# The first product's bias as an added bfloat16 TensorE product, and GELU read from the bank, in the last stage of a gated two-block network

### What does this kernel compute?

```python
def simple_rms_norm(x, dim):
    rms = jnp.sqrt(jnp.mean(x * x, axis=-1, keepdims=True) + EPS_RMS)
    return x / rms * dim ** (-0.5)

def activation_quant(x):
    scale = 127.0 / jnp.clip(jnp.max(jnp.abs(x), axis=-1, keepdims=True), EPS_Q)
    return jnp.clip(jnp.round(x * scale), -128, 127) / scale

def weight_quant(w):
    return jnp.sign(w) * jnp.mean(jnp.abs(w))

def bit_linear(x, w, b, dim_in):
    x_norm = simple_rms_norm(x, dim_in)
    x_q = activation_quant(x_norm)
    w_q = weight_quant(w)
    return jnp.einsum('bsd,od->bso', x_q, w_q) + b

h = bit_linear(x, w1, b1, DIM)
h = jax.nn.gelu(h, approximate=False)
return bit_linear(h, w2, b2, INNER)     # then x = x + tanh(gate) * this
```

### What was edited?

The bias is split once, at the start of the stage, into three bfloat16 parts, which go out to DRAM and come back as six rows of a tile that is otherwise zero. For each token the inverse of `from_q` is split into three bfloat16 parts too, and written beside the quantised x, so that one more 128-deep product of the two adds bias / from_q to the bank. GELU then reads each bank with `from_q` as its scale and writes `h`. ScalarE's order becomes square x, scale h, GELU, square h, copy x out, copy h out; VectorE's becomes statistics and quantising of x, rounding of h, statistics of h, the finish. The statistics use `xb` first, and `load_x` waits for `x_scaled` besides `xb_done`.

```diff
@@ -1977,7 +1977,11 @@
     with ExitStack() as ctx:
         mem = Alloc(ctx, nc, "f_")
         w1t, w2t, wmean, gain2 = c.w1t, c.w2t, c.wmean, c.gain2
-        b1 = mem.sb("b1", [P, INNER])
+        b1 = mem.sb("b1", [IC, P])
+        b1_left = mem.sb("b1_left", [IC, P])
+        b1_part = [mem.sb(f"b1_part{i}", [IC, P], BF16) for i in range(3)]
+        b1_rows = mem.sb("b1_rows", [P, INNER], BF16)
+        left = mem.sb("left", [P, TT, 2])
         b2 = mem.sb("b2", [P, D])
         b2g = mem.sb("b2g", [P, D])
         magic = mem.sb("magic", [P, 1])
@@ -1994,8 +1998,8 @@
         from_q = [mem.sb(f"from_q{i}", [P, TT]) for i in range(2)]
         xs = mem.sb("xs", [P, TT, D])
         xb = mem.sb("xb", [P, TT, D])
-        xq = mem.sb("xq", [P, TT, D], BF16)
-        xqt = mem.sb("xqt", [P, TT, DC, P], BF16)
+        xq = mem.sb("xq", [P, TT, D + P], BF16)
+        xqt = mem.sb("xqt", [P, TT, DC + 1, P], BF16)
         h = mem.sb("h", [P, TT, INNER])
         hq = mem.sb("hq", [P, TT, INNER], BF16)
         hqt = mem.sb("hqt", [P, TT, IC, P], BF16)
@@ -2006,6 +2010,11 @@
         Y = mem.bank("Y")

         b1_arrived = mem.sem("b1_arrived")
+        b1_split = mem.sem("b1_split")
+        b1_stored = mem.sem("b1_stored")
+        b1_rows_set = mem.sem("b1_rows_set")
+        zeros = mem.sem("zeros")
+        inverse = mem.counter("inverse", 4 * TT)
         b2_arrived = mem.sem("b2_arrived")
         b2g_done = mem.sem("b2g_done")
         passed = mem.sem("passed")
@@ -2015,13 +2024,12 @@
         x_stat = mem.counter("x_stat", 7 * TT)
         x_rinv = mem.counter("x_rinv", TT)
         x_scaled = mem.counter("x_scaled", TT)
-        xq_done = mem.counter("xq_done", TT)
+        xq_done = mem.counter("xq_done", 2 * TT)
         xb_done = mem.counter("xb_done", TT)
         XT_full = mem.counter("XT_full", TT)
         xt_done = mem.counter("xt_done", TT)
         H_full = mem.counter("H_full", 4 * TT)
-        h_done = mem.counter("h_done", 4 * TT)
-        gelu_done = mem.counter("gelu_done", TT)
+        gelu_done = mem.counter("gelu_done", 4 * TT)
         h_sq = mem.counter("h_sq", TT)
         h_stat = mem.counter("h_stat", 7 * TT)
         h_rinv = mem.counter("h_rinv", TT)
@@ -2034,12 +2042,16 @@
         y_stored = [mem.counter(f"y_stored{t}", 16) for t in range(TT)]
         ctx.callback(mem.end)
         block = ctx.enter_context(nc.Block())
+
+        ROWS = (0, 1, 2, 0, 1, 0)
+
         @block.sync
         def _(sp):
             for s in (*x_arrived, *y_stored):
                 s.start(sp)
             def load_x(turn, t):
                 sp.wait_ge(*xb_done.at(turn, t + 1 - TT))
+                sp.wait_ge(*x_scaled.at(turn, t + 1 - TT))
                 sp.dma_start(x[:, t, :], scr.x[2][turn, :, t, :]).then_inc(x_arrived[t].sem, 16)

             def store_y(turn, t):
@@ -2055,7 +2067,14 @@

             load_x(0, 0)
             sp.dma_start(b2[:], io["L1_ffn_b2"].partition_broadcast(P)).then_inc(b2_arrived, 16)
-            sp.dma_start(b1[:], io["L1_ffn_b1"].partition_broadcast(P)).then_inc(b1_arrived, 16)
+            sp.dma_start(b1[:], io["L1_ffn_b1"].rearrange("(o p) -> o p", p=P)).then_inc(b1_arrived, 16)
+            sp.wait_ge(b1_split, 5)
+            for part in range(3):
+                sp.dma_start(scr.bias[part].rearrange("(o p) -> o p", p=P), b1_part[part][:]).then_inc(b1_stored, 16)
+            sp.wait_ge(b1_stored, 3 * 16)
+            sp.wait_ge(zeros, 2)
+            for row, part in enumerate(ROWS):
+                sp.dma_start(b1_rows[row:row + 1, :], scr.bias[part:part + 1, :]).then_inc(b1_rows_set, 16)
             tile_steps(sp, step)
             for s in y_stored:
                 sp.wait_ge(s.sem, 16 * (PAIRS + 1))
@@ -2064,6 +2083,8 @@
         def _(pool):
             x_rinv.start(pool)
             h_rinv.start(pool)
+            pool.memset(b1_rows[:], 0.0).then_inc(zeros, 1)
+            pool.memset(xq[:, :, D:D + P], 0.0).then_inc(zeros, 1)

             def power(which, ready, steps, turn, t):
                 pool.wait_ge(*steps.at(turn, 7 * t + 2))
@@ -2086,20 +2107,21 @@
             keep_awake(pe, Y, c, AWAKE)

             def turn_x(turn, t):
-                pe.wait_ge(*xq_done.at(turn, t + 1))
+                pe.wait_ge(*xq_done.at(turn, 2 * t + 2))
                 pe.wait_ge(*xt_done.at(turn, t))
-                for k in range(DC):
+                for k in range(DC + 1):
                     last = pe.transpose(XT[:, k * P:(k + 1) * P], xq[:, t, k * P:(k + 1) * P], c.ident_bf[:])
                 last.then_inc(XT_full.sem, 1)

             def first_product(turn, t):
                 pe.wait_ge(*xt_done.at(turn, t + 1))
                 for n in range(4):
-                    pe.wait_ge(*h_done.at(turn, 4 * t + n - 3))
+                    own = slice(n * 512, (n + 1) * 512)
+                    pe.wait_ge(*gelu_done.at(turn, 4 * t + n - 3))
                     for k in range(DC):
-                        last = pe.matmul(H[n][:], xqt[:, t, k, :], w1t[:, k, n * 512:(n + 1) * 512],
-                                         start=(k == 0), stop=(k == DC - 1))
-                    last.then_inc(H_full.sem, 1)
+                        pe.matmul(H[n][:], xqt[:, t, k, :], w1t[:, k, own], start=(k == 0), stop=False)
+                    pe.wait_ge(b1_rows_set, 16 * len(ROWS))
+                    pe.matmul(H[n][:], xqt[:, t, DC, :], b1_rows[:, own], start=False, stop=True).then_inc(H_full.sem, 1)

             def turn_h(turn, t):
                 pe.wait_ge(*hq_done.at(turn, t + 1))
@@ -2144,14 +2166,17 @@
             def keep_x(turn, t):
                 act.wait_ge(*XT_full.at(turn, t + 1))
                 act.wait_ge(*H_full.at(turn, 4 * (t + 1 - TT)))
-                act.activation(xqt[:, t, :, :].rearrange("p k q -> p (k q)"), XT[:, 0:D], ACT.Copy).then_inc(xt_done.sem, 1)
+                act.activation(xqt[:, t, :, :].rearrange("p k q -> p (k q)"), XT[:, 0:D + P], ACT.Copy).then_inc(xt_done.sem, 1)

             def gelu(turn, t):
-                act.wait_ge(*h_done.at(turn, 4 * t + 4))
-                act.activation(h[:, t, :], h[:, t, :], ACT.Gelu).then_inc(gelu_done.sem, 1)
+                act.wait_ge(*hq_done.at(turn, t + 1 - TT))
+                for n in range(4):
+                    act.wait_ge(*H_full.at(turn, 4 * t + n + 1))
+                    act.activation(h[:, t, n * 512:(n + 1) * 512], H[n][:], ACT.Gelu,
+                                   scale=from_q[0][:, t:t + 1]).then_inc(gelu_done.sem, 1)

             def square_h(turn, t):
-                act.wait_ge(*gelu_done.at(turn, t + 1))
+                act.wait_ge(*gelu_done.at(turn, 4 * t + 4))
                 act.wait_ge(*h_stat.at(turn, 7 * (t - TT) + 2))
                 act.wait_ge(*h_sq.at(turn, t))
                 act.activation(junk[1][:], h[:, t, :], ACT.Square, accum_out=ss[1][:, t:t + 1]).then_inc(h_sq.sem, 1)
@@ -2177,10 +2202,10 @@
                     scale_h(*a)
                 for a in back(1):
                     gelu(*a)
+                for a in back(1):
+                    square_h(*a)
                 for a in back(0):
                     keep_x(*a)
-                for a in back(1):
-                    square_h(*a)
                 for a in back(2):
                     keep_h(*a)

@@ -2189,10 +2214,11 @@

         @block.vector
         def _(dve):
-            for s in (x_stat, x_scaled, xq_done, xb_done, h_done, h_stat, hq_done, y_done):
+            for s in (x_stat, x_scaled, xq_done, xb_done, inverse, h_stat, hq_done, y_done):
                 s.start(dve)
             dve.memset(magic[:], MAGIC).then_inc(magic_set, 1)

+            dve.wait_ge(zeros, 2)
             dve.wait_ge(b2_arrived, 16)
             dve.tensor_scalar(b2g[:], b2[:], c.gates[:, 3:4], None, ALU.mult).then_inc(b2g_done, 1)
             dve.wait_ge(b2g_done, 1)
@@ -2226,22 +2252,44 @@
                 dve.tensor_scalar(ve[0][:, col], ss[0][:, col], 1.0 / D, EPS_RMS, ALU.mult, ALU.add).then_inc(x_stat.sem, 1)

             def quantise_x(turn, t):
+                dve.tensor_tensor(xb[:, t, :], x[:, t, :], b2g[:], ALU.add).then_inc(xb_done.sem, 1)
                 factors(turn, t, 0, x_stat, x_rinv, D, wmean[:, 0:1])
                 dve.wait_ge(*x_stat.at(turn, 7 * t + 7))
                 dve.tensor_scalar(xs[:, t, :], x[:, t, :], to_q[0][:, t:t + 1], MAGIC, ALU.mult,
                                   ALU.add).then_inc(x_scaled.sem, 1)
-                dve.tensor_tensor(xb[:, t, :], x[:, t, :], b2g[:], ALU.add).then_inc(xb_done.sem, 1)
+                inverse_parts(turn, t)
                 dve.wait_ge(*x_scaled.at(turn, t + 1))
                 dve.wait_ge(*XT_full.at(turn, t + 1 - TT))
-                dve.tensor_scalar(xq[:, t, :], xs[:, t, :], -MAGIC, 127.0, ALU.add, ALU.min).then_inc(xq_done.sem, 1)
-
-            def bias(turn, t):
+                dve.tensor_scalar(xq[:, t, 0:D], xs[:, t, :], -MAGIC, 127.0, ALU.add, ALU.min).then_inc(xq_done.sem, 1)
+
```

(47 more changed lines are left out.)

### Where does the old version spend its time?

One profiled execution on the slowest core, in us unless ns is written; L12 is line 12 of the kernel. 1 busy time (PEld: TensorE's weight loads), 2 busy tenths in 40 slices (PEclk: granted clock), 3 DMA queues, 4 the chain that ended last, 5 costly groups with the idle time before them and its releaser, 6 DMA issues. The chain is left out here.

```text
span 2278.0 us, 33248 instructions
## 1 busy us (share of the span) xinstructions
PE 1998.4 (88%) x10738; PEld 1529.4 (67%) x10738; DVE 1402.0 (62%) x2379; ACT 1065.5 (47%) x2545; POOL 418.1 (18%) x502
## 2 busy tenths in 40 slices
PE   6999479999989999969997999999599979996877
PEld 5878357777767767748886777878478856663433
DVE  6787266666666666654225655554534258885887
ACT  3333156666656666643114312112224248885776
POOL 1111044444444444420000000000000002221000
PEclk9999789999999999999998999999799989997899
DMA  5666663232323230016424211221584222321111
GB/s 210 240 239 249 219 176 96 81 82 77 84 76 102 56 102 20 28 57 231 156 93 157 72 57 37 74 56 36 178 294 155 73 90 94 111 66 65 43 41 42
DMA packets 192221, 251.41 MB, mean 110 GB/s; under 512 B 11473, under 2 KB 143697, under 8 KB 181713
## 3 DMA queue, kind: packets, MB, share of 16 engines
q1 hardware_dynamic: 192080, 249.67, 33.5%
HBM read 153.16 MB, written 96.47 MB: 110 GB/s over the span
## 5 line engine op out<-in xcount | busy, mean ns | idle before, releaser
L930 ACT ACTIVATE at_prob<-at_S,at_bias,at_rq 128x384 f32<-128x384 f32 (+1 forms) x256 | 184.3, 731 | 165.6 <-DVE at_bias L1016 159.4
L1027 DVE TENSOR_TENSOR at_pt_lo<-at_PT,at_pt_hi 128x512 fp32r<-128x512 f32 x224 | 148.9, 689 | 92.5 <-ACT at_pt_hi L937 92.5
L798 POOL TENSOR_SCALAR at_prob<-at_prob,at_rsum 128x384 f32<-128x384 f32 (+1 forms) x256 | 161.1, 642 | 174.5 <-DVE at_rsum L1022 174.4
L857 PE MATMUL at_PT<-c_ident,at_prob 128*128 128x128 f32 x896 | 127.8, 277 | 44.5 <-DVE at_pt_lo L1027 44.5
L1444 ACT ACTIVATE gu_silu<-gu_G 128x512 f32<-128x512 f32 x64 | 38.3, 598 | 269.9 <-PE gu_G L103 260.8
L937 ACT ACTIVATE at_pt_hi<-at_PT 128x512 fp32r<-128x512 f32 x224 | 128.0, 604 | 52.9 <-PE at_PT L857 52.9
L1007 DVE TENSOR_REDUCE at_nmax<-at_S 128x1 f32<-128x384 f32 (+1 forms) x256 | 147.7, 616 | 4.6 <-PE at_S L850 4.1
L857 PEld LDWEIGHTS at_PT<-c_ident,at_prob 128*128 128x128 f32 x896 | 97.7, 140 | 76.0 <-DVE at_pt_lo L1027 71.6
L1477 DVE TENSOR_TENSOR gu_h<-gu_silu,gu_U 128x512 f32<-128x512 f32 x64 | 44.0, 688 | 154.5 <-PE gu_U L103 109.6
L846 PE MATMUL at_S<-at_k_hi,at_q_hi 128*128 128x384 f32 (+1 forms) x256 | 112.8, 441 | 16.8 <-DVE at_q_lo L1032 13.4
L789 POOL TENSOR_TENSOR at_rq<-at_qv,c_minus_half 128x4 f32<-128x4 f32 x64 | 65.2, 1019 | 287.9 <-DVE at_qv L1002 287.9
(11 more groups left out here) (259 smaller groups left out, 5652.5 us busy)
## 6 DMA issues: line engine op xcount, KB each, us to landing
wide<-at_ot SPq DMA_DIRECT2D x64, 256.0 KB, 2.8
wide<-gu_h SPq DMA_DIRECT2D x64, 256.0 KB, 3.2
o_a<-wide SPq DMA_DIRECT2D x14, 1024.0 KB, 4.9
d_a<-wide SPq DMA_DIRECT2D x14, 1024.0 KB, 4.8
keys_hi<-kv_kt_hi SPq DMA_DIRECT2D x8, 1024.0 KB, 4.0
keys_lo<-kv_kt_lo SPq DMA_DIRECT2D x8, 1024.0 KB, 6.0
values_hi<-kv_v_hi SPq DMA_DIRECT2D x8, 1024.0 KB, 8.0
values_lo<-kv_v_lo SPq DMA_DIRECT2D x8, 1024.0 KB, 9.6
```

What stands on the lines that cost most here:

```text
L798: pool.tensor_scalar(prob[u % 2][:, h, 0:n], prob[u % 2][:, h, 0:n], rsum[:, s:s + 1], 1.0, ALU.mult, ALU.mult).then_inc(normed.sem, 1)
L857: last = pe.transpose(bank_of("p", u, kb)[:, h * P:(h + 1) * P], prob[u % 2][:, h, kb * P:(kb + 1) * P], c.ident[:])
L930: act.activation(prob[u % 2][:, h, 0:n], S[h][:, 0:n], ACT.Exp, bias=bias[:, s:s + 1], scale=rq[u % 4][:, h:h + 1], accum_out=sums[:, s:s ...
L1027: dve.tensor_tensor(pt_lo[f % 4][:], bank_of("p", u, kb)[:], pt_hi[f % 4][:].bitcast(F32), ALU.subtract).then_inc(pt_done.sem, 1)
```

### How long did it take before?

| what | value |
|---|---|
| median of 3 runs | 2278.67 us (2277.96 to 2279.81) |
| the profiled execution's own time | 2279.74 us |
| its span in the trace | 2278.0 us |
| TensorE busy | 1998.4 us, 88% of the span |
| VectorE busy | 1402.0 us, 62% |
| ScalarE busy | 1065.5 us, 47% |
| mean granted TensorE clock | 0.957 of 2.4 GHz |
| last stage, from its first load to the end | 2071.49 to 2278.0 us of the span |

### Did it help?

New time over old: 0.9873, so faster.

| | before | changed |
|---|---|---|
| median | 2278.32 us (2277.71 to 2279.81) | 2249.72 us (2247.69 to 2251.34) |
| ratio, with its 95% interval | 1 | 0.9873 (0.9856 to 0.9890) |
| span of the profiled execution | 2278.0 us | 2247.9 us |

The change makes the kernel 28.6 us faster.

What follows compares the result with a forecast made beforehand. The prediction took VectorE to set the pace before, and three engines waiting on each other to give 10.3 us a step afterwards. Its terms, -21 + 5 - 1.5 = -17.5 us, gave 2261 us, range 2250 to 2273.

Steps and rivals of the forecast that it cites:

- Faster, by the steady steps: Last stage: 15 steps at about 10.3 us instead of 11.7 us give back 21 us; chance of faster 0.87.
- VectorE sets the pace, it is idle for under 1 us of a step, so it needs about 10.0 us afterwards: Last stage, 11.54 us between bias groups: VectorE loses 2.73 us of bias, gains 1.0 us of single-column operations.
- the 11.7 us named later: Mean step of the last stage before the change, from which the forecast took its gain of 1.4 us a step.
- Three engines at 9.6 to 10.0 us wait on each other, 10.3 us: Last stage's step afterwards: VectorE 10.0, ScalarE 9.6 and TensorE 9.7 us, waiting on each other, give about 10.3 us.
- ScalarE's estimate of 9.6 us: ScalarE's step in the last stage, with about 0.7 us more for GELU as four instructions that read banks.
- the surcharge for waiting: Last stage: engines needing 9.6 to 10.0 us wait on each other, so the step was put at about 10.3 us.
- TensorE's estimate of 9.7 us: TensorE's step in the last stage: 4.52 + 3.62 + 1.06 + 0.50 us, with a fifth product per bank and fifth turn.
- instead of 21: Microseconds that 15 steps of the last stage were to give back, 1.4 us each.
- The start costs 5 us: Last stage's start: bias load, split, store and six row loads in one chain, second x tile behind them, 5 us.
- The tail saves 1.5 us: End of the last stage: GELU can follow the banks one by one, saving 1.5 us.
- The clock recovers: TensorE's clock, falling to 1.2 GHz every second step, stays mostly at 2.4 GHz with less idle time.
- -17.5 us predicted: Whole change: -21 us from the steps, +5 us at the start, -1.5 us at the tail.

### Why the kernel is faster, and where the prediction went wrong

**The main cause is the order of the work; the bias leaving VectorE pays only behind it.** The change does two things: it moves the bias off VectorE (2.73 us a step) into an added TensorE product, and it reorders what ScalarE and VectorE do in a step. The kernel before was held by a ring, a chain of operations that closes on itself once a step. It runs through three engines. ScalarE copied the turned x before it squared h; the copy waits for TensorE's turns, these wait for VectorE's quantised x, and VectorE can't finish the statistics of h without the square, and the next x is quantised only behind them in its queue. The two ends of it in the timeline of the kernel before:

```profile
2110.77 0.42 DVE L2236 TENSOR_SCALAR f_xq<-f_xs 128x512 bf16<-128x512 f32 x1
...
2111.25 0.40 PE L2092 MATMUL f_XT<-c_ident_bf,f_xq 128*128 128x128 bf16 x4 [0.94 <-DVE f_xq L2236]
...
2111.68 0.60 ACT L2147 ACTIVATE f_xqt<-f_XT 128x512 bf16<-128x512 bf16 x1 [1.78 <-PE f_XT L2092]
2112.18 1.90 ACT L2157 ACTIVATE f_junk<-f_h 128x2048 f32<-128x2048 f32 x1
...
2114.20 0.16 DVE L2256 TENSOR_SCALAR f_ve<-f_ss 128x1 f32<-128x1 f32 x1 [0.82 <-ACT f_junk L2157]
```

ScalarE is idle for 1.78 us before the copy, and VectorE for 0.82 us before the end of the statistics. Two runs show it from both sides. With ScalarE's two operations exchanged and nothing else, the kernel before went from 2279.0 to 2261.2 us. With the bias product and GELU from the bank but both old orders, it took 2283.1 us, 4 us more than before: VectorE's 2.73 us turned into waits, as the rounding, now without the bias ahead of it, waited 1.9 us a step for ScalarE's scaling, and the ring closed through it, 11.98 us a turn.

**With the product, either order opens the ring, and only then is VectorE's relief worth something.** With the product and only VectorE's order new the kernel took 2251.6 us; with the product and only ScalarE's order new, 2255.6 us; with all, 2249.7 us. Beside ScalarE's new order, the rest of the change is worth 2261.2 - 2249.7 = 11.5 us. That part does need the bias gone: before, VectorE had 10.2 us of work in a step, and with ScalarE's new order alone most steps took just these 10.2 us, with VectorE working 93.1 of 96 us. As long as the bias stays on VectorE, no order can be expected to do better. VectorE's new order without the product, and both new orders without it, were not run.

**What sets the time now is ScalarE.** In the changed kernel it works for 94.1 of 96 us, between 2104 and 2200 us. With its square of h halved the step fell from 9.38 to 9.01 us; with the added products left out, 0.86 us a step less for TensorE, the steady steps stayed at 9.35 us or more. The chain that ended last, as the profile follows it back, names TensorE for 86% of 2100 to 2220 us; two engines that release each other nearly at once are hard to tell apart that way, and the two runs decide which of them is the limit.

The steps of the prediction, one by one:

- *Faster, by the steady steps.* Right: the whole gain is there.
- *VectorE sets the pace, it is idle for under 1 us of a step, so it needs about 10.0 us afterwards.* This is the step that failed. VectorE's length of step before held the ring's waits: about 0.95 us a step for the square of h (10.4 us in 11 waits) and 0.26 us for the square of x. I took 2.73 us off the whole step and carried the waits over as if they were work. VectorE's work was 10.2 us a step before and is 83.67 / 96 x 9.38 = 8.2 us afterwards, not 10.0. The sum is loose too: from the 11.54 us that it starts with, 2.73 off and 1.0 on make 9.8 us, and 10.0 comes out only from the 11.7 us named later. The order of the step was in the diff, and I gave it no term.
- *Three engines at 9.6 to 10.0 us wait on each other, 10.3 us.* ScalarE's estimate of 9.6 us was near the 9.38 us measured; the surcharge for waiting was not there, since ScalarE hardly waits at all. TensorE's estimate of 9.7 us was high: in a steady step its groups follow each other, from start to start, by 4.10, 3.46 and 0.28 us, the last takes 1.06 us, and 0.46 us is idle: 8.9 us of work. Five products start 1.08 us apart, so twenty take 4.3 us and not 4.52, and the rest of the difference is that each group starts while the one before it still ends. The mean of the 15 steps fell from 11.52 to 9.36 us; they gave back 32.5 us instead of 21.
- *The start costs 5 us.* It costs 3.0 us: from the stage's first load to the first reduction of h it is 19.2 us in place of 16.2. In the changed kernel the loads of the further tiles of x are issued only at 2081.19 us, behind the bias's stores and row loads, where the kernel before issues them from 2073.12 us on, and VectorE waits 3.15 us for the second tile. In the other kernels with this chain of loads the same stretch takes 17.6 to 19.2 us, so the cost lies between 1.4 and 3.0 us. A kernel with the loads of x moved ahead was not run.
- *The tail saves 1.5 us.* It saved 0.4 us.
- *The clock recovers.* Right: 1.00 in 2104 to 2200 us, where it was 0.91. But the fallen clock had cost the kernel before little. Among 13 of its steps the six with a granted clock of 0.74 to 0.87 took 11.60 to 11.89 us and the seven with 0.97 to 1.00 took 11.54 to 11.67 us, 0.1 us less in the mean: the ring set the step at either level. Two steps following each other show it (stretch, its length, busy us and instructions of PE, PEld, DVE, ACT and POOL, granted clock, DMA share, GB/s):

```profile
2181.26:2192.86 11.60, 8.31 (x52) 4.17 (x52) 10.25 (x25) 8.81 (x9) 1.10 (x2) 1.00 0.17 45
2192.86:2204.46 11.60, 9.87 (x52) 4.95 (x52) 10.24 (x24) 8.82 (x9) 1.10 (x2) 0.85 0.15 45
```

In the changed kernel, where TensorE is close to the limit, a fall does cost something: the only one behind its first reduction of h, at 2101 to 2105 us, is followed by a step of 10.70 us in place of 9.35. In the kernel before, the products that ran partly at 1.2 GHz stood behind 2.2 to 4.1 us of TensorE's idle time before the turns, though 3.3 us was at times not followed by a fall; in the changed kernel the idle time is 0.46 us in a steady step, and its one fall stands behind three idle times of 0.7 to 1.1 us. The Trainium skill, TensorE: Matmul & The Clock Gate, section "HAM oscillation — how this bites in real kernels", describes such a fall after idle time between groups of products; the traces agree in kind.

The terms together: -32.5 + 3.0 - 0.4 = -29.9 us in the stage against -17.5 us predicted, and 0.3 us ahead of it; the spans differ by 30.1 us, the medians by 28.6 us. Nearly all of the miss is the step, 11.5 us too little gained; the start, 2 us too dear, and the tail, 1.1 us too much saved, partly cancel.

### What carries over to other kernels?

If no engine is full in the steady part, don't take a removed instruction off the step of the busiest one: first follow one turn of the ring, from an instruction to its own next occurrence, and see whether the removed work lies on it and what closes in its place. In fixed queues an operation that waits for another engine should stand behind one that is ready, above all when the result of the ready one is wanted elsewhere; here that exchange of two operations alone was worth 18 us of 2279. Take waits and work apart before adding up an engine's step.

### What did the runs show of the hardware that was not expected?

GpSimd's power of a single column takes 0.55 us where nothing of this kind stands beside it, as in this stage of the kernel before, but 0.93 us where VectorE adds two tiles from on-chip memory beside it, as the new place of that addition makes it do in every step:

```profile
2142.74 0.68 DVE L2255 TENSOR_TENSOR f_xb<-f_x,f_b2g 128x512 f32<-128x512 f32 x1
2142.90 0.93 POOL L2091 TENSOR_TENSOR f_rinv<-f_ve,c_minus_half 128x1 f32<-128x1 f32 x1 [1.89 <-DVE f_ve L2252]
```

With VectorE's old order in the changed kernel, where the addition comes later in a steady step, it took 0.55 us each time; only for the first two tiles, for which there is nothing to round yet and the addition stands beside it again, did it take 0.95 and 0.94 us. The Trainium skill, SBUF — State Buffer, section "SBUF: two separate sides", says that a VectorE operation with two SBUF inputs and a GpSimd operation that reads SBUF exclude each other for a whole instruction. The trace agrees as far as it can be seen there: the power begins 0.16 us into the addition, takes 0.38 us longer than elsewhere and ends 0.41 us after the addition has ended. VectorE then waits 0.44 us for it, which costs nothing as long as ScalarE is the limit.

GELU on 512 columns with a scale for each token takes 701 ns, where the SiLU of an earlier stage on as many columns, without one, takes 598 ns. No run tells the part of the scale from that of the function.
